# Another order of work at the entry of a fused Mamba and mixture-of-experts kernel's loop, and dt's logarithm a turn later

**Profile.** One profiled execution on the slowest core, in us unless ns is written; L12 is line 12 of the kernel. 1 busy time (PEld: TensorE's weight loads), 2 busy tenths in 40 slices (PEclk: granted clock), 3 DMA queues, 4 the chain that ended last, 5 costly groups with the idle time before them and its releaser, 6 DMA issues.

```text
span 1716.8 us, 27483 instructions
## 1 busy us (share of the span) xinstructions
PE 1514.6 (88%) x6796; PEld 936.6 (55%) x6796; DVE 1512.5 (88%) x2462; ACT 1285.0 (75%) x2433; POOL 1002.3 (58%) x585
## 2 busy tenths in 40 slices
PE   5998469999999999999999898989899999997887
PEld 4665135655555555655556565656555555654332
DVE  6777489999999999999999999999999999963896
ACT  3555368787878887887878787878888888766687
POOL 2777746666666656575656575656666666642234
PEclk9677779999999999999999999999999999998899
DMA  7999832333433343333433433433333433452794
GB/s 233 355 295 354 286 114 73 100 91 100 112 92 100 93 113 88 100 89 99 104 99 92 112 87 101 107 94 94 100 92 97 105 89 88 115 131 38 240 295 158
DMA packets 178472, 228.38 MB, mean 133 GB/s; under 512 B 45967, under 2 KB 145048, under 8 KB 178331
## 3 DMA queue, kind: packets, MB, share of 16 engines
q1 hardware_dynamic: 137422, 166.02, 31.8%
q0 software_dynamic: 25584, 35.54, 11.1%
q10 hardware_dynamic: 15328, 25.20, 4.4%
HBM read 146.17 MB, written 80.53 MB: 132 GB/s over the span
## 4 chain that ended last, share of the span: by engine, by line
DVE 34%; PE 22%; ACT 15%; issue 14%; ACTq 3%; POOL 1%; DMA 1%; DVEq 0%; POOLq 0%; SPq 0%
DVE area L1460 7%; PE psX L1097 5%; DVE area L1473 5%; DVE area L1469 4%; PE psY L1118 4%; DVE area L1490 3%; DVE more L1525 3%; ACT area L705 3%; ACT h_T L742 3%; PE psH L1083 2%; PE psT L1145 2%; ACTq L726 2%; PE psT L1175 2%; PE psT L1069 2%; ACT L747 1%
## 5 line engine op out<-in xcount | busy, mean ns | idle before, releaser
L586 POOL TENSOR_TENSOR area<-area,more 128x1024 f32<-128x1024 f32 x256 | 600.0, 2361 | 481.7 <-DVE area L1469 246.1
L1490 DVE TENSOR_TENSOR area<-area,psD 128x1024 f32<-128x1024 f32 x256 | 310.3, 1212 | 0.3 <-issue 0.3
L1083 PE MATMUL psH<-w_sb,ffn_xT 128*128 x524 | 255.7, 611 | 44.8 <-DVE area L1504 38.9
L570 POOL DMA_INDIRECT expert_d<-y_out,meta x135 | 220.9, 1636 | 77.8 <-ACT y_out L721 48.1
L1118 PE MATMUL psY<-ident,area 128*128 128x128 f32 x2048 | 252.4, 277 | 0.0
L1118 PEld LDWEIGHTS psY<-ident,area 128*128 128x128 f32 x2048 | 223.8, 142 | 13.4
L705 ACT ACTIVATE area<-area,A_sb 128x512 f32<-128x512 f32 x256 | 170.0, 712 | 80.2 <-DVE area L1473 43.5
L1097 PE MATMUL psX<-w_sb,h_T 128*128 x720 | 180.3, 394 | 13.1 <-issue 10.4
L699 ACT ACTIVATE psD<-area,A_sb 128x512 f32<-128x512 f32 x256 | 174.8, 683 | 11.1 <-POOL area L577 4.8
L1083 PEld LDWEIGHTS psH<-w_sb,ffn_xT 128*128 128x128 f32 x524 | 92.4, 192 | 146.2 <-issue 145.6
L557 POOL DMA_INDIRECT sorted_x<-area,place x128 | 128.0, 1000 | 72.7 <-issue 37.4
(11 more groups left out here) (236 smaller groups left out, 2721.2 us busy)
## 6 DMA issues: line engine op xcount, KB each, us to landing
more<-B_rows_d SPq DMA_DIRECT2D x128, 512.0 KB, 4.0
xin<-sorted_x SPq DMA_DIRECT2D x135, 128.0 KB, 2.5
area<-L_attn_x SPq DMA_DIRECT2D x8, 1024.0 KB, 6.4
xnT_d<-w_sb ACTq DMA_DIRECT2D x16, 512.0 KB, 6.8
expert_d<-area ACTq DMA_DIRECT2D x8, 1024.0 KB, 11.6
ssm_d<-w_sb ACTq DMA_DIRECT2D x16, 512.0 KB
w_sb<-L_ffn_w SPq DMA_DIRECT2D x16, 512.0 KB
more<-ssm_d SPq DMA_DIRECT2D x16, 512.0 KB, 3.8
```

The source lines that it names most:

```text
L570: pool.indirect_dma_start(out=expert_d, out_offset=bass.IndirectOffsetOnAxis(ap=meta_tok[:, t % RING, :], axis=0), in_=y_out[:, t % 2, :], ...
L586: pool.tensor_tensor(inflow[:, k], dtx, B_rep[par][:, k].rearrange("p (a t) -> p a t", a=1).to_broadcast([P, KD, CHUNK]), ALU.mult).then_i ...
L1083: nc.tensor.matmul(h_bank(t), ffn_xT[:, k, :], w1_sb[:, bass.ds(e, 1), k, :].rearrange("p o h -> p (o h)"), start=(k == 0), stop=False)
L1490: V.tensor_tensor(h, h, C_rep[k].rearrange("p (a t) -> p a t", a=1) .to_broadcast([P, KD, CHUNK]), ALU.mult).then_inc(S[f"hC{k}_done"], 1)
```

**Old kernel.**

| what | before |
|---|---|
| median of 3 runs | 1719.26 us (1716.1 to 1726.77) |
| the profiled execution: its own time, its span | 1718.58 us, 1716.8 us |
| busy DVE (VectorE) / PE (TensorE) / ACT (ScalarE) / POOL (GpSimd) | 88% / 88% / 75% / 58% of the span |
| chain that ended last: DVE / PE / ACT / issue | 34% / 22% / 15% / 14% of the span |
| line 557, POOL, indirect DMA of the scatter, 128 of them | 1000 ns each |
| line 1490, DVE, product with C, 256 of them | 1212 ns each |
| line 1495, DVE, statistics of a hidden tile, 131 of them | 684 ns each |

**Reference program.**

```python
# Mamba layer (8 sequences; D = 256 features, N = 16 states)
x_ssm, x_gate = split(xn @ W_in + b_in)
x_conv = silu(causal_conv_of_4_taps(x_ssm) + conv_b)
B, C   = split(x_conv @ W_bc + b_bc)
dt     = softplus(x_conv @ W_dt + b_dt)
h      = h * exp(dt * A) + (dt * x_conv) * B          # A = -exp(A_log); over time, for each state
y      = sum_n(h * C) + x_conv * D
mamba  = layernorm(y * silu(x_gate) @ W_out + b_out + xn) * ln_g + ln_b
# mixture of 8 experts, the best 2 for each token
gates  = softmax(xn @ gate_w); topw, topi = top_k(gates, 2)
h      = gelu(layernorm(xn @ w1[e] + b1[e]) * g1[e] + be1[e])
ffn    = sum over the 2 of weight * (h @ w2[e] + b2[e])
ffn    = layernorm(ffn + xn) * fln_g + fln_b
```

**Change tried.** On ScalarE, the last group's take_ssm comes behind exp_of and behind the first chunk's conv_silu; the first chunk's gate0 and bc_middle come behind its dt. On TensorE, the last group's ranks comes ahead of the first chunk's tasks, gate0 is done fourth instead of first, and the first spread_C1 comes ahead of the first transposes. On VectorE, finish_dt comes ahead of bc_lowest, and in turn 0 hidden_stats and hidden_norm come behind both products with C and the first half of the next chunk's convolution. In every chunk but the last, dt's logarithm (soft_ln) comes in turn 6 of 8 instead of 5 (DT_TAKEN is 5), and bc_middle in turn 6, between the two gelus, instead of at the end of turn 5 (BC_TAKEN is 3).

```diff
--- before.py
+++ after.py
@@ -681,7 +681,6 @@
                 take_ssm(j)
                 copy_T(j + 1)
                 keep(j + 1)
-            take_ssm(TURNS - 1)
             exp_of(TURNS - 1)
             nc.scalar.activation(A_sb[:, :, :], A_sb[:, :, :], ACT.Exp).then_inc(S["A_exp"], 1)
             act.wait_ge(S["A_exp"], 1)
@@ -817,15 +816,16 @@
 
             act.wait_ge(S["scattered_first"], 16 * 2 * FIRST)
             act.wait_ge(S["xn_stored"], 16 * FIRST_TURNS)
-            take("gate0", 0, 0)
             conv_silu(0)
+            take_ssm(TURNS - 1)
             with_exp()
             take("bc", 0, 0)
-            bc_middle(0, 0)
             take("dt0", 0, 0)
             take("dt1", 0, 0)
             soft_exp(0)
             soft_ln(0)
+            take("gate0", 0, 0)
+            bc_middle(0, 0)
             act.wait_ge(S["join_zero"], 2)
             decay0_of(0, 0, 0, 0, 0)
             decay0_of(0, 1, 0, 0, 0)
@@ -873,15 +873,16 @@
                             if pr == 0:
                                 if ended:
                                     copy_sum(c)
-                        if pr == BC_TAKEN + 2 and more:
-                            bc_middle(g, ahead)
                         if pr == DT_TAKEN and more:
                             soft_exp(g)
+                        if pr == DT_TAKEN + 1 and more:
                             soft_ln(g)
                         if pr % 2 == 0:
                             with_gelu()
                             if u > 0:
                                 gelu(u - 1)
+                            if pr == BC_TAKEN + 3 and more:
+                                bc_middle(g, ahead)
                             gelu(u)
                             with_exp()
                         if pr == PAIRS - 1 and g + 1 < CHUNKS:
@@ -1177,23 +1178,22 @@
                 m.then_inc(S["out_ready"], 1)
 
 
+            ranks(TURNS - 1)
             pe.wait_ge(S["ssm_taken"], 2 * KD * TURNS)
-            order = ["gate0", "bc", "dt0", "dt1", "gate1"]
+            order = ["bc", "dt0", "dt1", "gate0", "gate1"]
             for at, name in enumerate(order):
                 if at:
                     wait_taken(order[at - 1], 0)
                 task(name, 0)
-                if name == "bc":
-                    ranks(TURNS - 1)
             pe.wait_ge(S["tables_ready"], 1)
             pe.wait_ge(S["pick_ready"], 1 + PARTS)
             spread_C0(0, 0, 0, 0)
+            spread_C1(0, 1, 0)
             transpose_x(0)
             pe.wait_ge(S["w_ffn"], W_FFN)
             pe.wait_ge(S["b_rows_in"], 48)
             up(0)
             transpose_x(1)
-            spread_C1(0, 1, 0)
             for b in range(BATCH):
                 for half in range(2):
                     for pr in range(PAIRS):
@@ -1589,9 +1589,8 @@
             step(V.tensor_scalar(block_f[0:1, :], block_f[0:1, :], float(P), None, ALU.mult))
             V.tensor_copy(row_of[:, :], block_f[0:1, :]).then_inc(S["tables_ready"], 1)
             bc_residue(0, 0)
+            finish_dt(0, 0)
             bc_lowest(0, 0)
-
-            finish_dt(0, 0)
             dve.wait_ge(S["scattered"], 16 * 2 * (LAST - FIRST))
             dve.wait_ge(S["xn_stored"], 16 * TURNS)
             dve.wait_ge(S["join_zero"], 2)
@@ -1607,19 +1606,24 @@
                             gate(c, ahead)
                         if pr == BC_TAKEN + 1 and more:
                             bc_residue(g, ahead)
+                        if pr == DT_TAKEN + 2 and more:
+                            finish_dt(g, ahead)
                         if pr == BC_TAKEN + 4 and more:
                             bc_lowest(g, ahead)
-                        if pr == DT_TAKEN + 2 and more:
-                            finish_dt(g, ahead)
                         scan1_of(u, pr * 2 + 1, half)
                         if half == 0:
                             keep_last(u, pr * 2)
-                        hidden_stats(u)
+                        if u > 0:
+                            hidden_stats(u)
                         times_C(u, pr * 2 + 1, 1, half)
-                        hidden_norm(u)
+                        if u > 0:
+                            hidden_norm(u)
                         times_C(u, pr * 2, 0, half)
                         if pr == CONV_TURN - 1 and more:
                             convolve(g, 0)
+                        if u == 0:
+                            hidden_stats(u)
+                            hidden_norm(u)
                         if pr == CONV_TURN and more:
                             convolve(g, 1)
                             pad_left(half == 0)
```

**Forecast.** GpSimd's scatter was taken to bound the kernel at the loop's entry; 3.0 us from the scatter, 3.5 us from turn 0 and 4.5 us from the loop summed to 11 us, giving 1708 us, range 1696 to 1719 us.

**Outcome.** New time over old: 0.9965, so close to no change.

| what | before | after |
|---|---|---|
| median | 1719.26 us | 1713.63 us |
| the profiled execution: its own time, its span | 1718.58, 1716.8 us | 1714.87, 1713.1 us |
| busy DVE / PE / ACT / POOL | 88 / 88 / 75 / 58% | 88 / 88 / 75 / 58% |
| chain: DVE / PE / ACT / issue | 34 / 22 / 15 / 14% | 34 / 24 / 13 / 12% |
| POOL, indirect DMA of the scatter | 1000 ns | 994 ns |

The kernel is 0.35% faster: ratio 0.9965, 95% interval 0.9952 to 0.9978, some 6 us. One of the 15 runs after, in a slow state that nothing here explains, took 3640.55 us, and the ratio is taken without it. In the kernel after, ScalarE's lines have numbers lower by one and TensorE's higher by one.

A forecast was written before the change was run, and what follows sets the result against it.

The forecast's parts named there:

- the likeliest case: Whole kernel: a time within 1% of the kernel before, given a chance of 0.74.
- the entry's 6.5 us: Loop entry: 3.0 us from the scatter's wait and 3.5 us from turn 0, together 6.5 us.
- second term: Turn 0 of the entry: VectorE's 5.1 us pause filled with 4.7 us of work, less about 1.2 us; 3.5 us.
- The scatter: Loop entry: earlier places remove the last group's scatter wait; sorted rows, first expert tile and first scan come 3.0 us earlier.
- Turn 0: Products with C and half the convolution fill VectorE's pause before the first hidden tile's statistics; 3.5 us net.
- The loop: Each later chunk: moving the logarithm out of a turn with busy ScalarE wins about 0.3 us, 4.5 us over 15.
- It moves forward whole: Behind the entry: nothing holds the loop to a clock of its own, so the entry's 6.5 us carries through.
- The way to slower: Turn 6, 15 chunks: logarithm and bc_middle each delay gelus and TensorE 1.06 us; about 1745 us; slower by over 1%: 0.07.

The follow-up runs named there:

- the entry's part alone: The changed kernel with logarithm, bc_middle and finish_dt in the loop put back as before; median 1714.6 us, ratio 0.9971.
- the loop's part alone: The kernel before with only the logarithm a turn later, bc_middle between the gelus and finish_dt ahead of bc_lowest; median 1716.17 us, ratio 0.9974.

**Why the prediction was right, and where its sum was off.**

The kernel came out 0.35% faster, 1713.63 us where 1708 us was predicted. The main cause is the entry to the loop, which became 6.3 us shorter; the change inside the loop won 1.3 us, once, because in the later chunks TensorE bounds the turns that it relieves. With the entry's part alone the kernel took 1714.6 us; with TensorE relieved of one projection the same change inside the loop was worth 20 us. The direction and the likeliest case (within 1%) were right; the predicted sum, 11 us, was nearly twice the measured 5.6. That the entry's 6.5 us met the measured 6.3 is luck, since its second term came about in another way than foreseen.

- **The scatter, predicted 3.0 us: right.** The last group's scatter was to lose its wait of 3.26 us for its places. That wait is gone, and the first scan came 3.9 us earlier; most of what comes on top of the 3.0, 0.9 us, is an issue beside finish_dt's first product on VectorE, which took 1.06 us instead of 1.93. The size changes from run to run: the wait was 3.26, 1.71 and 4.47 us in the three profiled executions with the old order, and none was left in the five with the new one. The second scan of turn 0 started at 215.5 to 221.3 us in the three and at 212.4 to 214.8 us in the five.
- **Turn 0, predicted 3.5 us: less came, and mostly by another way.** VectorE's pause of 5.1 us ahead of the first hidden tile's statistics was to be filled with 4.7 us of work, less about 1.2 us for a wait for the tile's root. The turn went from 15.97 to 13.64 us, 2.3 us less. About 2.1 us of that come from the tile itself, which the prediction let come forward only with the scan: it was ready 5.6 us after the scan's start instead of 7.7, so there was less of a pause to fill. In the old order, with the new entry, the turn would have taken about 13.9 us (an estimate from the rows of an execution with that order), so the new order as built won some 0.3 us. The term that was mis-sized is "half the convolution (2.32 us)": placed there it took 4.34 us, because it met GpSimd's products. The wait for the root was 0.60 us instead of 1.2. With the convolution moved behind the hidden tile's normalisation, where GpSimd was done, it took 2.32 us and the turn 12.33 us; that this is 3.6 us less than before, close to the 3.5, is again with the earlier tile's 2.1 us in it. The prediction took the duration from rows where GpSimd was idle, its products having ended at 225.87 us; in the same trace every later half convolution, 29 of them, met a product with its first step, which took 1.10 to 1.75 us instead of 0.75. The Trainium skill, SBUF — State Buffer, section "Who interferes with whom", has this: an instruction of VectorE with two SBUF inputs contends with an instruction of GpSimd that reads SBUF. The trace agrees: the first step took 2.69 us and ended 0.56 us after GpSimd's products, the next two took 0.76 and 0.75 us.
- **The loop, predicted 0.3 us in each of 15 chunks: wrong by its spread.** The logarithm was to leave a turn in which VectorE waits 1.20 us for ScalarE's root. The prediction saw that TensorE comes next, since the scan already waited 0.29 us for its sums, and counted these 0.3 us as won; but a scan that waits for TensorE behind the wait for ScalarE has TensorE as its later limit already, and taking ScalarE's wait away wins nothing there. In the first chunk, which has no output projection, 1.32 us were won; in a middle chunk the 1.20 us wait for the root became a wait of 1.47 us for TensorE, and over chunks 1 to 14 the turns stayed as long as before (together 0.6 us longer). That TensorE is the cause is shown by the runs without the weight products of one output projection: with them left out of the old kernel the time stayed at 1720.22 us, with them left out of the changed one it fell to 1692.73 us, and between these two the stretch was 1.06 to 1.59 us shorter in each of chunks 0 to 14.
- **"It moves forward whole" (what the entry wins reaches the end): nearly.** From a lead of 7.57 us after the first chunk 5.43 us were left at the last turn. In the profiled executions 1.7 us of that lie in turn 2 to 3 of odd chunks, where the changed kernel was granted a clock of 0.81 four times and the old one once. The windows of that stretch in chunk 3, after (start:end, length, busy us and instructions of PE, PEld, DVE, ACT and POOL, then granted clock, DMA share and GB/s):

```profile
484.94:494.13 9.19, 8.49 (x36) 5.63 (x37) 8.55 (x12) 7.14 (x15) 6.27 (x3) 0.81 0.30 95
```

and before:

```profile
492.20:500.70 8.50, 7.68 (x38) 4.86 (x38) 8.46 (x11) 6.75 (x15) 5.71 (x3) 1.00 0.29 84
```

  9.19 us at 0.81 against 8.50 us at 1.00; 1.00 is the upper of the two levels, 2.4 GHz, and 0.81 the mean of a stretch spent partly at the lower, 1.2 GHz, where eight matmul instructions took 3.58 us instead of 1.99. Just ahead TensorE had waited 1.27 us for VectorE, and 1.18 us in the kernel before, whose clock stayed up. With the entry's part alone one such stretch was at 0.81, with the loop's part alone three, and in the two changed kernels with another order in turn 0 two each (one of them at 0.82). That points at the loop's part, but these are single executions, and the granted clock over whole runs is the same before and after (0.956 and 0.9565 in the mean), so a link to the change is not shown.
- **The way to slower, the logarithm and bc_middle delaying turn 6's gelus and TensorE behind them: did not happen.** bc_middle ran from 777.91 us, where ScalarE in the kernel before had waited 1.27 us for TensorE's transposes between the gelus. With TensorE relieved the changed kernel's turns were shorter by as much as in the first chunk, so the later gelus gave nothing back.

What stays open: by the times the loop's part alone was worth 3.6 us, by its turns 1.3 us, and the entry's part alone 5.2 us, so the two parts together would give more than the whole. Runs of one kernel differ by several us, longer at a lower granted clock, and both of these kernels were granted slightly more than the kernel before (0.9577 and 0.9578 against 0.9560); these experiments do not split that further. Why the first expert tile came earlier than the scatter's end explains was not tried either.

**What to carry to other kernels.**

When a wait for one engine is taken away, read in the same turn how long the next-latest engine could still be waited for: here 1.20 us was taken away and all of it came back as a wait for TensorE, whose instructions in that turn stood without a pause in the trace before too. A duration that is to fill a gap must be taken from rows where the neighbours are busy as they will be in the gap; VectorE's steps with two SBUF inputs cost more beside GpSimd (up to 1.75 us instead of 0.75 in this loop). Before a gain is put down to a new order, the arrival of what it waits for has to be compared too: of 2.3 us in turn 0, 2.1 came from a tile that was there earlier. A change that wins nothing on one limit may be worth a lot once the next limit is lifted: 1.3 us became 20.

**What the hardware showed beyond that.**

The stretched steps of the convolution add up to 23 us of VectorE's time over the loop, before and after alike (29 steps, each against 0.76 us); what moving the convolution or GpSimd's products would win of it was not tried.

GpSimd's indirect DMA issues, 0.97 us each, became longer when VectorE ran a two-input operation in SBUF. The timeline after, 164 to 200 us:

```profile
179.87 1.29 DVE L1581 TENSOR_TENSOR w_sb<-w_sb,te 1x1096 f32<-1x1096 f32 x1
...
179.97 2.04 POOL L557 DMA_INDIRECT sorted_x<-area,place  x1 [0.31 <-issue]
...
183.02 1.29 DVE L1586 TENSOR_TENSOR w_sb<-w_sb,te 1x1096 f32<-1x1096 f32 x1
...
183.58 1.58 POOL L557 DMA_INDIRECT sorted_x<-area,place  x1 [0.30 <-issue]
```

The issue at 179.97 us ends 0.85 us after VectorE's product (181.16 us), and the one at 183.58 us 0.85 us after the next (184.31 us); so does the one at 209.38 us in the kernel before, 0.85 us after finish_dt's first product. Issues that began during the reductions between them (1.28 us) took their 0.96 us.

The first expert tile came earlier than the scatter's end explains: its transposes started at 215.37 us instead of 221.03, 5.7 us earlier, with the last scatter issue 3.95 us earlier. The load of the rows was issued 3.5 us after that last issue instead of 5.8 (212.40 and 218.67 us); that the earlier tables moved the weight loads out of the way was not tried. The transposes no longer wait for the rows there: before, TensorE's idle time ahead of them ended with the rows' DMA, after, they follow spread_C1, which waits for the first scan.
